# First block of a token-sorted mixture-of-experts kernel in plain fp32 matmuls, with its products in another order

## The diff under test

- The operands of the first block's matmuls are no longer split; each matmul is one in plain fp32 (`xt1`, `ht1` and `ctx_raw` are fp32). The splitting of `ctx` and of the turned rows goes.
- `SEQ` becomes four tiles, the three experts that begin within a tile, then the other four tiles. Statistics of the first half come in step 8, its normalization and turning in steps 10 and 11 of the same pipeline (`"n"` turns); the step `("t", 0, 0)` goes.
- The residual is added to PSUM by a matmul with the identity (`residual`); statistics and normalization read PSUM, and ScalarE copies the sum to `xs` (`keep_rows`).
- VectorE centers rows in place of ScalarE; GpSimd takes over small sums of the statistics and copies the three tiles in which an expert begins (`begun`).
- The shared expert's weights are staged in other free buffers, and seven of the 14 pieces are split before the shared units (before, six were rounded and four split there).

```diff
--- before.py
+++ after.py
...
-    return ([("t", 0, 0)] + sh[0][:2] + [("t", 1, 0)] + sh[0][2:3] + [("r", 0, 0)] + sh[0][3:4]
+    return (sh[0][:2] + [("t", 1, 0)] + sh[0][2:3] + [("r", 0, 0)] + sh[0][3:4]
             + [("r", 1, 0)] + sh[0][4:5] + [("p", 0, 0)] + sh[0][5:] + sh[1][:1] + [("q", 0, 0)] + sh[1][1:])
...
-SEQ = ([("t", t) for t in range(5)] + [("e", e) for e in range(1, E1)] + [("t", t) for t in range(5, NT)])
+SEQ = ([("t", t) for t in range(4)] + [("e", e) for e in range(1, E1)] + [("t", t) for t in range(4, NT)])
 X_FIRST = 2
-X_AT = {0: (2, 3), 1: (4,), 2: (5,), 3: (6,), 4: (7,)}
+X_AT = {0: (2,), 1: (3, 4), 2: (5, 6), 3: (7,)}
+
+STATS_AT = {0: (3, 4), 1: (5, 6), 2: (7,)}
 HALF_DONE = SEQ.index(("e", E1 - 1)) + 1
...
-HI_AT = {1: [1], 2: [2], 8: [3], 9: [4], 10: [5]}
-LO_AT = {6: [0], 7: [1], 8: [2], 10: [3]}
-HI_STEPS = {UNITS[u]: 6 + u for u in range(8)}
-LO_STEPS = {T_STEPS[0]: 4, **{UNITS[u]: 5 + u for u in range(9)}}
-STORE_AFTER = 7, 9
-
-
-def halvings():
+NORM_AT = {10: (0, 1), 11: (2, 3)}
+N_AT = {10: (0, 1), 11: (2, 3)}
+
+
+HI_AT = {-1: [0, 1], 1: [2], 2: [3], 4: [4], 5: [5], 6: [6]}
+LO_AT = {-1: [0], 1: [1], 3: [2], 4: [3], 5: [4], 6: [5], 7: [6]}
+HI_STEPS = {UNITS[u]: 7 + u for u in range(7)}
+LO_STEPS = {UNITS[u]: 7 + u for u in range(7)}
+STORE_AFTER = 9, 11
...
-POWERS = {3: (0, 2), 5: (2, 4), 7: (4, 6)}
+TURNED = {what: n for n, what in enumerate(turns())}
+
+POWERS = {4: (0, 2), 6: (2, 4), 7: (4, 6)}
...
+
+            freed = {4: 1, 5: 2, 6: 4, 7: 6, 10: 8, 11: 9, 12: 10, 13: 11}
             for n in range(NSTG):
-                if n >= NSTAGE:
-                    sp.wait_ge(lo_ok, n - NSTAGE + 1)
-                elif n:
-                    sp.wait_ge(clo_ok, E1)
+                if n in freed:
+                    sp.wait_ge(lo_ok, freed[n])
+                if n == 3:
+                    sp.wait_ge(mask_ok, 1)
+                if n == 8:
+                    sp.wait_ge(pair_ok, NP)
                 view, dst, _, _ = stage_views(n)
-                sp.dma_start(dst, view).then_inc(stage_in[n % NSTAGE], 16)
...
+            def deviations2(t):
+
+                pool.wait_ge(mv_ok, NT + t + 2)
+                nc.gpsimd.tensor_tensor(rstd[:, t:t + 2], ve[:, t:t + 2], half_neg[:, t:t + 2],
+                                        ALU.pow).then_inc(rstd_ok, 2)
+                pool.wait_ge(rstd_ok, NT + t + 2)
+                nc.gpsimd.tensor_tensor(shift[:, t:t + 2], minus[:, t:t + 2], rstd[:, t:t + 2],
+                                        ALU.mult).then_inc(ln_ok, 2)
...
+                nc.gpsimd.tensor_tensor(share_e[:], rstd_e[:], mask_e[:], ALU.mult).then_inc(share_e_ok, 1)
+                pool.wait_ge(copied, TURNED["x", NT - 1] + 1)
+                flat = xn[:].rearrange("p t d -> p (t d)")
+                for e in range(E1 - 1):
+                    at = nc.gpsimd.snap(at_t[e] * D, min_val=0, max_val=(NT - 1) * D)
+                    nc.gpsimd.tensor_copy(xe[:, e].rearrange("p k n -> p (k n)"), flat[:, bass.ds(at, D)])\
+                        .then_inc(xe_ok, 1)
...
-            nc.scalar.activation(eg[:, 0:1], zeros[:, 0:1], ACT.Silu)
-            for e in range(E1):
-                act.wait_ge(ctx_in[e], 16)
-                nc.scalar.copy(w1_hi[:, e], ctx_raw[:, e]).then_inc(chi_ok, 1)
...
-            def center(t):
-                act.wait_ge(mean_ok, t + 1)
-                nc.scalar.activation(xn[:, t], xs[:, t], ACT.Identity, bias=minus[:, t:t + 1]).then_inc(xn_ok, 1)
+            nc.scalar.activation(eg[:], eg[:], ACT.Silu)
...
                 act.wait_ge(ln_ok, t + 1)
-                nc.scalar.activation(xn[:, t], xs[:, t], ACT.Identity, bias=shift[:, t:t + 1],
+                nc.scalar.activation(xn[:, t], yflat[:, t * D:(t + 1) * D], ACT.Identity, bias=shift[:, t:t + 1],
                                      scale=rstd[:, t:t + 1]).then_inc(xn_ok, 1)
+
+            def keep_rows(b):
+
+                nc.scalar.copy(xs[:, 2 * b:2 * b + 2], yall[:, b].rearrange("p (t d) -> p t d", t=2)).then_inc(added1, 1)
...
-            def halve_x(t):
-                act.wait_ge(turned, HALVED["x", t] + 1)
-                nc.scalar.copy(xt_hi[:, :, t * P:t * P + P], turn_view("x", t)).then_inc(half_hi, 1)
-
-            def halve_h(q):
-                act.wait_ge(turned, HALVED["h", q] + 1)
-                if q >= RING:
-                    act.wait_ge(pair_ok, q - RING + 1)
-                nc.scalar.copy(hq_hi[:, q % RING], turn_view("h", q)).then_inc(half_hi, 1)
+            def copy_x(t):
+                act.wait_ge(turned, TURNED["x", t] + 1)
+                nc.scalar.copy(xt1[:, t], turn_view("x", t)).then_inc(copied, 1)
+
+            def copy_h(q):
+                act.wait_ge(turned, TURNED["h", q] + 1)
+                if q >= YP:
+                    act.wait_ge(pair_ok, q - YP + 1)
+                nc.scalar.copy(ht1[:, q % YP], turn_view("h", q)).then_inc(copied, 1)
+
+            def round_n(t):
+                act.wait_ge(turned, TURNED["n", t] + 1)
+                nc.scalar.copy(xt_hi[:, :, t * P:t * P + P], turn_view("n", t)).then_inc(nhi_ok, 1)
...
                 for t in X_AT.get(q, ()):
-                    halve_x(t)
-                    if t + 1 < NT:
-                        center(t + 1)
-                if q + 1 < NP and SEQ[q + 1][0] == "e":
-
-                    e = SEQ[q + 1][1] - 1
-                    act.wait_ge(half_hi, HALVED["x", NT - 1] + 1)
-                    nc.scalar.copy(xe_hi[:, e], xt_hi[:, :, bass.ds(at_x[e], P)].bitcast(F32)).then_inc(xehi_ok, 1)
+                    copy_x(t)
+                for t in NORM_AT.get(q, ()):
+                    normalize(t)
                 if q:
-                    halve_h(q - 1)
+                    copy_h(q - 1)
+                for t in N_AT.get(q, ()):
+                    round_n(t)
                 for n in HI_AT.get(q, ()):
                     split_hi(n)
-                if q == NP - 1:
-                    normalize(0)
-                    normalize(1)
-                if q == NP:
-                    normalize(2)
-                    normalize(3)
+            keep_rows(0)
+            keep_rows(1)
...
-                    if h == 0:
-                        for t in range(TH, NT):
-                            normalize(t)
...
+                    if u == 0:
+                        for t in range(TH, NT):
+                            normalize(t)
+                        keep_rows(2)
+                        keep_rows(3)
...
             def statistics(t):
+
                 dve.wait_ge(x_in[t], 16)
                 link(nc.vector.bn_stats(st[:, t], xs[:, t]))
-                link(nc.vector.bn_aggr(mv[:, t], st[:, t]))
-                nc.vector.tensor_scalar(ve[:, t:t + 1], mv[:, t, 1:2], EPS, None, ALU.add).then_inc(mv_ok, 1)
-                nc.vector.tensor_scalar(minus[:, t:t + 1], mv[:, t, 0:1], -1.0, None, ALU.mult).then_inc(mean_ok, 1)
...
+                nc.vector.bn_aggr(mv[:, t], st[:, t]).then_inc(mv_ok, 1)
+                dve.wait_ge(mv_ok, t + 1)
+                nc.vector.tensor_scalar(xn[:, t], xs[:, t], mv[:, t, 0:1], None, ALU.subtract).then_inc(xn_ok, 1)
...
-                nc.vector.tensor_tensor(xs[:, t:t + 2], yall[:, b].rearrange("p (t d) -> p t d", t=2),
-                                        xs[:, t:t + 2], ALU.add).then_inc(added1, 1)
-                dve.wait_ge(added1, b + 1)
-                nc.vector.bn_stats(st[:, t], xs[:, t])
-                link(nc.vector.bn_stats(st[:, t + 1], xs[:, t + 1]))
+                nc.vector.bn_stats(st[:, t], yall[:, b, 0:D])
+                link(nc.vector.bn_stats(st[:, t + 1], yall[:, b, D:2 * D]))
                 nc.vector.bn_aggr(mv[:, t], st[:, t])
                 link(nc.vector.bn_aggr(mv[:, t + 1], st[:, t + 1]))
+                nc.vector.tensor_scalar(minus[:, t:t + 2], mv[:, t:t + 2, 0], -1.0, None, ALU.mult)
                 nc.vector.tensor_scalar(ve[:, t:t + 2], mv[:, t:t + 2, 1], EPS, None, ALU.add).then_inc(mv_ok, 2)
...
-            for e in range(1, E1):
-                split_ctx(e)
...
-            statistics(0)
-            for t in range(X_FIRST):
-                statistics(t + 1)
-                halve_x(t)
+            for n in LO_AT[-1]:
+                split_lo(n)
+            for t in range(X_FIRST + 1):
+                statistics(t)
...
+                for t in STATS_AT.get(q, ()):
+                    statistics(t)
+                for t in N_AT.get(q, ()):
+                    rest_n(t)
                 for n in LO_AT.get(q, ()):
                     split_lo(n)
-                if q == NP - 1:
+                if q == HALF_DONE + 1:
                     dve.wait_ge(pair_ok, HALF_DONE)
                     statistics2(0)
                     statistics2(2)
-                    shifts(0)
-                    shifts(2)
+            dve.wait_ge(pair_ok, NP)
+            statistics2(TH)
+            statistics2(TH + 2)
...
+            def residual(t):
+
```

(167 more changed lines are left out.)

93 lines of the change are left out of this document (21 added, 72 removed).

## The computation

```python
# block 1: x + f(layernorm(x))
expert_ids = jnp.minimum(tid // tokens_per_expert, E - 1)        # E = 4
for e in range(E):
    g = jax.nn.silu(jnp.einsum('bsd,fd->bsf', h, W[e]))          # gate, up and down: W = ctx
    u = jnp.einsum('bsd,fd->bsf', h, W[e])
    y = jnp.einsum('bsf,df->bsd', g * u, W[e])
    out = jnp.where((expert_ids == e)[..., None], y, out)
# block 2: x + f(layernorm(x))
probs = jax.nn.softmax(xf @ gate_w.T); top_p, top_i = jax.lax.top_k(probs, 2)
h = silu(xf @ fc1[e].T) * (xf @ fc2[e].T); out_e = h @ proj[e].T # 8 experts, 176 hidden
y = sum_e combine[:, e] * out_e + sigmoid(xf @ shared_gate.T) * shared(xf)   # shared: 704 hidden
```

## Baseline

| what | before |
|---|---|
| time, median of 3 (us) | 190.67 (189.6 to 190.75) |
| profiled execution: time, span (us) | 189.63, 187.9 |
| mean granted TensorE clock | 0.891 |
| TensorE matmul busy (us, share) | 146.1, 78% |
| VectorE, ScalarE, GpSimd busy (us) | 119.2, 90.3, 71.2 |
| chain that ended last | PE 55%, DVE 19%, ACT 10% |

### Its profile

The page is one execution under the profiler, slowest core; times in us unless marked ns, Lnnn a source line. Parts: engine busy times, 40 slices in busy tenths (PEclk is TensorE's granted clock), DMA queues, the critical chain, the costliest instruction groups (busy, mean ns, idle before and its releaser), DMA issues.

```text
span 187.9 us, 3378 instructions
## 1 busy us (share of the span) xinstructions
PE 146.1 (78%) x1012; PEld 131.3 (70%) x1012; DVE 119.2 (63%) x361; ACT 90.3 (48%) x211; POOL 71.2 (38%) x94
## 2 busy tenths in 40 slices
PE   4966489797268889999559969999999999994000
PEld 2964378796166679889357769999999998883000
DVE  3975456686917588678897588656654654168900
ACT  3605354656152668329810354656554755179400
POOL 4175510400110200000006757787777766405460
PEclk9999756999955999999975999999999999999555
DMA  4546100016300099542221323323343320094120
GB/s 118 192 86 229 53 28 0 3 57 196 133 0 3 0 285 311 162 133 64 92 109 54 91 84 91 108 87 99 91 100 83 112 105 7 2 312 187 59 95 17
DMA packets 8018, 18.97 MB, mean 101 GB/s; under 512 B 1887, under 2 KB 2912, under 8 KB 8002
## 3 DMA queue, kind: packets, MB, share of 16 engines
q1 hardware_dynamic: 5026, 11.55, 19.2%
q0 software_dynamic: 2976, 7.22, 13.2%
HBM read 14.56 MB, written 5.11 MB: 105 GB/s over the span
## 4 chain that ended last, share of the span: by engine, by line
PE 55%; DVE 19%; ACT 10%; issue 6%; DMA 4%; POOL 2%; POOLq 1%; ACTq 0%; DVEq 0%
PE tp L1136 19%; PE yall L1136 15%; PE z L1136 9%; PE yall L1361 3%; PE z L1164 3%; DMA xs<-x_in_dram,tok 2%; ACT yall L732 2%; DMA stage<-ws_dram 2%; POOL out_dram L539 2%; DVE work L1055 2%; DVE xt_lo L854 1%; DVE ws_lo L812 1%; DVE st L816 1%; ACT xn L554 1%; DVE xr L949 1%
## 5 line engine op out<-in xcount | busy, mean ns | idle before, releaser
L1136 PE MATMUL yall<-w_hi,h_hi 128*128 (+1 forms) x68 | 22.1, 332 | 5.4 <-ACT h_hi L577 5.4
L529 POOL DMA_INDIRECT rows_out<-yp,row x23 | 22.9, 997 | 8.7 <-issue 5.2
L492 POOL DMA_INDIRECT xr<-rows_in,src x9 | 9.2, 1026 | 38.5 <-DVE src L1046 36.1
L484 POOL TENSOR_TENSOR rstd<-ve,half_neg 128x2 f32<-128x2 f32 x8 | 5.6, 706 | 37.7 <-DVE ve L844 25.7
L1136 PE MATMUL yall<-w_lo,h_hi 128*128 (+1 forms) x68 | 19.1, 287 | 0.0
L1095 DVE TENSOR_TENSOR hp<-sp_,tp 128x176 f32<-128x176 f32 x23 | 7.8, 337 | 17.0 <-ACT sp_ L693 16.9
L661 ACT ACTIVATE work<-z 128x512 f32<-128x512 f32 (+1 forms) x12 | 7.1, 594 | 22.2 <-PE tp L1136 21.9
L1136 PEld LDWEIGHTS yall<-w_hi,h_hi 128*128 128x128 f32 x68 | 13.4, 197 | 5.7 <-ACT h_hi L577 5.6
L492 POOL DMA_INDIRECT stage<-rows_in,src x14 | 13.7, 977 | 5.6 <-issue 3.7
L1055 DVE TENSOR_TENSOR work<-work,tp 128x512 f32<-128x512 f32 x10 | 6.9, 687 | 13.9 <-ACT work L661 8.6
L1136 PE MATMUL tp<-w_hi,h_hi 128*128 x46 | 15.3, 333 | 0.0
(11 more groups left out here) (219 smaller groups left out, 455.1 us busy)
## 6 DMA issues: line engine op xcount, KB each, us to landing
stage<-wx_dram SPq DMA_DIRECT2D x8, 608.0 KB, 3.9
stage<-ws_dram SPq DMA_DIRECT2D x6, 384.0 KB, 3.5
stage<-rows_out SPq DMA_DIRECT2D x3, 512.0 KB, 4.6
stage<-ctx_t_dram SPq DMA_DIRECT2D x4, 256.0 KB, 4.2
rows_in<-xn SPq DMA_DIRECT2D x2, 512.0 KB
xr<-rows_out SPq DMA_DIRECT2D x1, 512.0 KB, 7.0
rows_out<-yp,row POOLq DMA_INDIRECT x23, 2.4
stage<-rows_in,src POOLq DMA_INDIRECT x14, 3.0
```

Of the source, the lines that this page charges most:

```text
L492: nc.gpsimd.indirect_dma_start(out=row_buf(j), out_offset=None, in_=rows_in, in_offset=bass.IndirectOffsetOnAxis(ap=src[:, j:j + 1].bitcas ...
L529: nc.gpsimd.indirect_dma_start(out=rows_out, out_offset=bass.IndirectOffsetOnAxis(ap=row[:, j:j + 1].bitcast(U32), axis=0), in_=yp[:, j % ...
L1136: return nc.tensor.matmul(ps, lhs, rhs, start=start, stop=stop, skip_group_check=True)
```

## On the chip

Run time went down by 5.8%.

The changed kernel takes 179.62 us (median of four) against 190.36 us: a ratio of 0.9422, with a 95% interval of 0.9369 to 0.9475. Ratios and intervals leave out slow runs, those more than 1.5% above the fastest of their kernel. The span of the profiled execution fell from 187.9 to 177.8 us, the mean granted clock rose from 0.891 to 0.927, and TensorE is busy about as long as before (145.4 us, before 146.1). VectorE fell from 119.2 to 107.5 us.

The account below looks back on a forecast made before the run. The first block, about 16 to 57.6 us, was taken to bound the gain: start near 17, 27 us of TensorE work to 44, plus 4 to 5 us, ends at 48 to 49. Taking 9 us less gave 181.5 us, range 176.5 to 187.0.

Parts of the forecast that it names:

- Its sum: First block ends at 48 to 49 us against 57.6; the sum is 8 to 10 us less, taken as 9.
- The removed gap: Between 48.0 and 57.5 us: normalization under remaining products removes some 6 us idle and about 2 us of half-clock matmuls.
- The order: First block: first four tiles finish four products before the end, so their statistics, normalization and transposes run under remaining products.
- The early tiles: Stretch from 20.5 to 30.5 us, clock 0.51: subtractions and centering between tiles go away; no separate size given.
- The price of plain fp32: First block's matmuls: a plain product takes 0.43 us (full clock) to 0.86 us (half clock), against 0.71 us split.
- its upper bound: TensorE, first block: 22 products 18.9 us, eight residual additions 3.4 us, 23 pairs of transposes about 5 us, together 27 us.
- Clock and late weights: First block: 4 to 5 us allowed for starving and lower clock; late weight loads may return a little of the gain.
- The way to slower: First block: plain products at half clock throughout, 1.7 us each, block ends near 66 us, kernel 198 us; slower 0.08.

## Looking back

### Why the prediction was right in its time and wrong in part of its reason

The prediction forecast 181.5 us within 176.5 to 187.0, and the kernel took 179.62 us. Its sum was 9 us less; 10.7 us were measured.

**The main cause of the 10.7 us is the new schedule around the first block's products, not their order, and only in smaller part plain fp32.** The schedule is several moves at once: statistics ahead of the tiles, centering on VectorE, the residual on TensorE, the first half's normalization under the products, weights staged early. With all of them and the order kept and the matmuls split again, the kernel took 182.60 us, 8.1 us below the kernel before; plain fp32 brings the other 3.0 us. Two parts of the schedule were sized, with plain fp32. Putting the first half's statistics and normalization back behind the products, with the old order, cost 5.6 us over the old order alone (184.14 against 178.52 us). Letting VectorE begin a tile's statistics only after ScalarE has copied the turn of the tile before cost 2.4 us (182.06 against 179.62 us). Few runs stand behind each, so the 3.0, the 5.6 and the 2.4 us are each good to about 2 us; they overlap and do not add up exactly.

**The removed gap: right in size, incomplete in cause.** The prediction said that the idle stretch between the last products and the shared units (TensorE busy 3.41 of 9.5 us) would go because normalization runs under the remaining products, and that the first shared unit would run at full clock, 2.9 us becoming 1.4. In the profile after, the first shared unit starts at 47.23 us (before 57.59) and takes 1.39 us. From the start of the last up product to that unit it is 6.8 us, before 13.8. But the same overlap in the split kernel took 189.41 us (old order) or 190.49 us (new order), so by itself it is worth 0.8% (0.5 to 1.1) at best. With the new order VectorE's additions, statistics and shifts took 5.1 us inside the loop, ahead of a multiplication that the next product needs, and TensorE idled 4.70 us there. In the changed kernel the same work holds VectorE for 2.5 us, because the addition is a matmul and the shift is made on GpSimd. Its timeline (start us, us):

```profile
38.93 0.42 DVE L860 BATCH_NORM_STATS2 st<-yall 128x6 f32<-128x256 f32 x1
...
41.30 0.18 DVE L865 TENSOR_SCALAR ve<-mv 128x2 f32<-128x2 f32 x1
41.39 1.09 DVE L885 SCALAR_TENSOR_TENSOR work<-work,share,z 128x256 f32<-128x256 f32 x2
```

TensorE then waits 0.46 us for the multiplication at 41.39, not 4.70:

```profile
41.91 0.44 PE L1205 MATMUL tp<-ident,work 128*128 128x128 f32 x2 [0.46 <-DVE work L885]
```

**The order: this step failed.** The prediction said that the reordering is what lets the statistics run under the remaining products. The changed kernel in the old order took 178.52 us, no longer than the changed one. The first half is then complete after eight products rather than seven, and three remaining ones cover its normalization but for a wait of 2.14 us; the old kernel started these statistics late because they stood late in VectorE's program. The new order costs a wait of 1.77 us at the first special product, which comes before its rows are copied.

**The early tiles: this step was mis-sized.** The prediction let the products end at 48 to 49 us, about where all but the last ended before (48.06), so it gave their part no gain beyond the gap; it named the subtractions and centering that go away, but put no number on them. With the order and the place of statistics undone but all else changed, all but the last two products ended at 40.4 us, some 7 us earlier once the last but one is allowed for, and the kernel took 184.14 us, 6 us less than before. With the overlap in, as in the changed kernel, less of it shows in front: the last up product starts at 40.43 us, 3.4 us earlier than before. Part of what held the products was a ring of waits for each tile: ScalarE's rounding, VectorE's subtraction and the next tile's statistics, ScalarE's centering, the turn. One round of it, in the chain of waits before, takes 2.95 us, 0.70 of them on TensorE:

```profile
21.12 0.38 ACT xt_hi L571
...
21.53 0.42 DVE xt_lo L854
21.95 0.34 DVE st L816
...
22.32 0.19 DVE mv L817
...
22.79 0.52 ACT xn L554
...
23.35 0.70 PE tp L1198 x2
24.07 0.38 ACT xt_hi L571
```

The new kernel does statistics and centering ahead, on one engine; the one run that put a chain between tiles back cost 2.4 us. How the rest divides between the split's work and the other moves (residual on TensorE, weights staged early) was not measured one by one.

**The price of plain fp32: right at its upper bound, by luck.** The prediction gave a plain product 0.43 us at full clock and 0.86 us at half clock, from the transposes; it takes 0.86 us at full clock, against 0.71 us for six split matmuls. At full clock a transpose of 128 columns takes 0.11 us, so a matmul costs twice as much for each column, and the bound meant for half clock met the price at full clock. TensorE pays 0.15 us for each of 22 products (eleven up, eleven down), 3.3 us, and the total is still 3.0 us better with it, because TensorE then waits less for VectorE. The Trainium skill (FP8 and Floating Point Precision, "TensorE Precision Notes") lists true fp32 as four passes through the array; the trace agrees roughly, 0.43 us for a plain matmul of 256 columns against 0.118 us for one of six split ones, 3.7 times.

**Clock and late weights.** The allowance of 4 to 5 us for starving and lower clock was close, though for idle time alone: from 13 to 48 us TensorE is busy 31.4 of 35 us (7.10, 8.21 and 16.11 in three stretches), at clock 1.00. That the end of the products, 47.6 us, fits the sum's 48 to 49 is in part luck too: the sum started near 17 us, and the block's first matmul, a residual, came at 13.26. The half clock that the kernel before had from 20.5 to 30.5 us was gone under the new schedule with split matmuls too, and also with the chain between tiles put back into the plain kernel, so neither the split nor that chain alone explains it. What the prediction left for late weights came back, as ScalarE's work and not as a late load: TensorE idles 1.98 us before its first down matmul of the shared units, while ScalarE normalizes, copies and rounds a weight piece. The half clock behind that wait (granted clock 0.54 from 55.9 to 59.5 us) costs about 0.9 us more.

**The way to slower did not come.** The prediction's strongest way to slower, plain products at half clock throughout and 1.7 us each, would have given 198 us; the clock was 1.00 and a product 0.86 us.

### What to carry to other kernels

When an engine program runs in order, moving a stage under other work helps only if the engine that does it has room ahead of its next critical instruction: look at that engine's timeline at the new place, and make the stage light first. Before crediting a change of order, ask whether the late work waited for data or merely stood late in a program; here the place in VectorE's program mattered (5.6 us, in the plain kernel) and the order of the products did not. A split that is cheaper on TensorE can cost more than it saves if its subtractions run on an engine that feeds TensorE: here six split matmuls were 0.15 us shorter than a plain product, and the kernel with them 3.0 us longer.

### What the runs showed of the hardware

A plain fp32 matmul of 128x128 by 256 columns takes 0.43 us at full clock, as much as two 128-column transposes at half clock; at full clock such a transpose takes 0.11 us. The granted clock stayed at 1.00 in stretches in which TensorE was busy only 7.05 of 10 us (the changed kernel with the chain between tiles put back) and 7.20 of 10 us (the changed kernel with the split put back). After 4.70 us of idle time in the kernel before with the new order and overlap, it was 0.50 from 50 to 60 us. After 1.98 us of idle time in the changed kernel it was 0.54 from 55.9 to 59.5 us, but with the old order of products, and an idle stretch of the same length before the same matmul, it stayed at 1.00 from 52 to 60 us.
